# Cross-attention with two heads to a row group, and key chunks of 512 and a rest

### What does this kernel compute?

```python
# layer 0, head size 8 (B=16, T=256, H=16; cross_input is [16, 1601, 64])
qc = _heads(x @ Wcq + bcq)
kc = _heads(cross_input @ Wck + bck)
vc = _heads(cross_input @ Wcv + bcv)
attc = jnp.einsum('bhqd,bhkd->bhqk', qc, kc) * scale
y = y + jnp.einsum('bhqk,bhkd->bhqd', jax.nn.softmax(attc, axis=-1), vc)
...
# layer 1, head size 32 (H=16, y is the normalized context)
q = jnp.einsum('bsc,hcd->bhsd', xn, wq)
k = jnp.einsum('btc,hcd->bhtd', yn, wk)
v = jnp.einsum('btc,hcd->bhtd', yn, wv)
a = jax.nn.softmax(jnp.einsum('bhsd,bhtd->bhst', q, k) * D ** (-0.5), axis=-1)
o = jnp.einsum('bhst,bhtd->bhsd', a, v)
```

### What was edited?

In the small one, `place` gives each head a row group of 32 rows: two heads of a group in one row group, side by side in the free dimension, and the next two in the next row group. Each head has 26 rows, two for its maximum and 24 for the three products, for the maxima and the scores alike. The maxima matmuls go from 96 to 26 rows, the score matmuls from 98 rows by two heads of queries to 26 rows by one head; heads come in the order 0, 2, 1, 3. The last 66 keys make two jobs of two heads, where one job held four. Weights are loaded in permuted columns by more transfers, query rows hold zeros from a small tensor, and the next batch's keys are made one step earlier. In the large one, the maxima are taken over three chunks of 512 keys and one of 66, where there were four of 402.

```diff
-    MAX_AT = 96
-    GQ = NG if small else 1
+    ROW0, MAX_AT = (2, 0) if small else (0, 96)
+    ROWS = ROW0 + 3 * D if small else 98
+
+    def place(g, hh):
+
+        return (32 * (2 * (g % 2) + hh // 2), 2 * (g // 2) + hh % 2) if small else (0, hh)
...
+    turns = (0, 2, 1, 3) if small else (0, 1, 2, 3)
+    max_jobs = [(qt, (hh,), c) for c in range(3) for qt in range(QT) for hh in turns]
+    max_jobs += [(qt, heads, 3) for qt in range(QT) for heads in (((0, 1), (2, 3)) if small else ((0, 1, 2, 3),))]
+    NM = len(max_jobs)
+    EARLY, MAX_SLOTS = 6, 10
...
-    if small:
-        max_jobs = [(qt, (hh,), c) for c in range(3) for qt in range(QT) for hh in range(HG)]
-        max_jobs += [(qt, tuple(range(HG)), 3) for qt in range(QT)]
-    else:
-        max_jobs = [(qt, (hh,), c) for c in range(4) for qt in range(QT) for hh in range(HG)]
-    MW = -(-S // 4) + -(-S // 4) % 2
-    max_cols = [(chunks[c][0], BANK) if c < 3 else (S - REST, REST) for c in range(4)] if small else \
-        [(min(c * MW, S - MW), MW) for c in range(4)]
-    NM = len(max_jobs)
-    EARLY, MAX_SLOTS = 6 if small else 8, 10
...
-        Q_AT, KEYS_AT, VALUES_AT, UNIT_STEPS, VALUE_STEPS = 2, (0, 4), (0, 4), (1,), (2,)
+        Q_AT, KEYS_AT, VALUES_AT, UNIT_STEPS, VALUE_STEPS = 2, (0, 4), (0, 4), (0,), (2,)
...
-            n_load = 7 + 2 * HG
+            n_load = 30 + 2 * HG
...
-                    for i, pair in enumerate(products):
-                        sp.dma_start(KS[32 * i:32 * i + 32, slot, :, :].bitcast(F32),
-                                     k_parts[slot].rearrange("(g p) j n -> j p g n", g=NG)[pair[1]]
-                                     ).then_inc(k_stacked[0][slot], 16)
...
+                    for R in range(4):
+                        sp.dma_start(QS[32 * R:32 * R + 2, slot, :, :].bitcast(F32), zero_rows[:, :, :]
+                                     ).then_inc(q_stacked[slot], 16)
+                        for i, pair in enumerate(products):
+                            rows = slice(32 * R + ROW0 + D * i, 32 * R + ROW0 + D * (i + 1))
+                            for buf, scratch, of, landed in ((KS, k_parts, 1, k_stacked[0]), (QS, q_parts, 0, q_stacked)):
+                                sp.dma_start(buf[rows, slot, :, :].bitcast(F32),
+                                             scratch[slot].rearrange("(R c d) j n -> R j d c n", R=4, d=D)[R, pair[of]]
+                                             ).then_inc(landed[slot], 16)
...
+                            base, col = place(g, hh)
+                            rows = slice(base, base + (ROWS if small else MAX_AT))
+                            ins = mm(psA[:, slot, j * n:j * n + n], QS[rows, slot_q, col, qt * P:qt * P + P],
+                                     KS[rows, slot_k, col, a:a + n], start=True, stop=True)
...
-                    if small:
-                        for h0 in range(0, HG, 2):
-                            ins = mm(out[:, h0:h0 + 2, :], KS[0:MAX_AT + 2, slot_k, k % NG, a:a + n],
-                                     QS[0:MAX_AT + 2, slot_q, k % NG, h0:h0 + 2, :], start=True, stop=True)
-                    else:
-                        for hh in range(HG):
-                            ins = mm(out[:, hh, :], KS[0:MAX_AT + 2, slot_k, hh, a:a + n],
-                                     QS[0:MAX_AT + 2, slot_q, 0, hh, :], start=True, stop=True)
+                    for hh in turns:
+                        base, col = place(k % NG, hh)
+                        ins = mm(out[:, hh, :], KS[base:base + ROWS, slot_k, col, a:a + n],
+                                 QS[base:base + ROWS, slot_q, col, :], start=True, stop=True)
```

More of the change, by code:

```diff
@@ L1110, in cross_attention @@
         KP = sb("KP", [P, 2, S], F32R)
-        QS = sb("QS", [P, QR, GQ, HG, T], F32R)
+        QS = sb("QS", [P, QR, HG, T], F32R)
         KS = sb("KS", [P, 2, HG, S], F32R)
@@ L1129, in cross_attention @@
         k_parts = nc.dram_tensor(f"{name}_k_parts", [2, P, 2, S], F32, kind="Internal").ap() if small else None
+        zero_rows = nc.dram_tensor(f"{name}_zero_rows", [2, HG, T], F32, kind="Internal").ap() if small else None
         psA = ps("psA", [P, SLOTS, BANK])
@@ L1143, in cross_attention @@
         written = sem("parts_written")
+        zeros_written = sem("zero_rows_written") if small else None
         q_stacked = [sem("q_stacked0"), sem("q_stacked1")]
@@ L1160, in cross_attention @@
         if small:
-            n_load = 7 + 2 * HG
+            n_load = 30 + 2 * HG
             n_first, n_clear = 7, 8
-            K_DMAS, Q_DMAS = len(products), HG * len(products)
+            K_DMAS, Q_DMAS = HG * len(products), HG * (len(products) + 1)
         else:
@@ L1194, in _ @@
                 if small:
[L1195 to L1199, removed]
+                    for odd in range(2):
+                        for pair in range(2):
+                            first = 32 * (2 * odd + pair)
+                            for dst, src in ((wq[:, :], w["wq"]), (wk[0:CC, :], w["wk"]), (wk[CC:P, :], w["wk"])):
+                                load(dst[:, first:first + 32].rearrange("c (G m) -> c G m", G=2),
+                                     src.rearrange("c (G o E m) -> o E c G m", o=2, E=2, G=2)[odd, pair])
+                            for half in range(2):
+                                for n, src in ((0, w["bq"]), (1, w["bk"])):
+                                    load(bias[first + 16 * half:first + 16 * half + 16, n:n + 1],
+                                         src.rearrange("a (G o E m) -> G o E m a", o=2, E=2, G=2)[half, odd, pair])
+                    load(wv[0:CC, :], w["wv"])
+                    load(wv[CC:P, :], w["wv"])
                     for hh in range(HG):
@@ L1233, in stack_queries @@
                     for i, pair in enumerate(products):
-                        sp.dma_start(QS[D * i:D * i + D, q_slot, 0, :, :].bitcast(F32),
+                        sp.dma_start(QS[D * i:D * i + D, q_slot, :, :].bitcast(F32),
                                      part[pair[0]]).then_inc(q_stacked[slot], 16)
@@ L1288, in step @@
                             if small:
-                                stack_batch(at.u, at.made, unit_jobs + jobs, NG * KT * at.b + KT)
+                                stack_batch(at.u, at.made, unit_jobs + jobs, NG * KT * at.b + 1)
                             else:
@@ L1307, in _ @@
                     load_kv(1, 1)
+                    sp.dma_start(zero_rows[:, :, :], QS[0:2, 0, :, :].bitcast(F32)
+                                 ).then_inc(zeros_written, 16)
+                    sp.wait_ge(zeros_written, 16)
                 for u in range(AHEAD):
@@ L1585, in score_maxima, with maxima_rows @@
                         slot = take()
-                        a, n = max_cols[c]
+                        a, n = (chunks[c][0], BANK) if c < 3 else (S - REST, REST)
                         for j, hh in enumerate(heads):
-                            ins = mm(psA[:, slot, j * n:j * n + n],
-                                     QS[0:MAX_AT, slot_q, g if small else 0, hh, qt * P:qt * P + P],
-                                     KS[0:MAX_AT, slot_k, g if small else hh, a:a + n], start=True, stop=True)
+                            base, col = place(g, hh)
+                            rows = slice(base, base + (ROWS if small else MAX_AT))
+                            ins = mm(psA[:, slot, j * n:j * n + n], QS[rows, slot_q, col, qt * P:qt * P + P],
+                                     KS[rows, slot_k, col, a:a + n], start=True, stop=True)
                         ins.then_inc(full[slot], 1)
-                def maxima_rows(s):
+                def maxima_rows(s, g):
                     pe.wait_ge(max_ready, s + 1)
@@ L1597, in maxima_rows @@
                         slot = take()
-                        first = MAX_AT
+                        first = place(g, h0)[0] + MAX_AT
                         for hh in range(h0, h0 + HG // ROW_JOBS):
@@ L1680, in step @@
                         if q == ROWS_AT and at.next_step:
-                            rows = maxima_rows(at.s + 1)
+                            rows = maxima_rows(at.s + 1, (k + 1) % NG)
                         if q in PAIRS:
@@ L1746, in _ @@
                 score_maxima(0, 0, 0, max_jobs)
-                rows = maxima_rows(0)
+                rows = maxima_rows(0, 0)
                 if not small:
@@ L1769, in _ @@
                 if small:
-                    clear.link(nc.vector.memset(KS[MAX_AT:P, :, :, :].bitcast(F32), 1.0))
-                    clear.link(nc.vector.memset(QS[:, :, :, :, :].bitcast(F32), 0.0))
+                    clear.link(nc.vector.memset(KS[:, :, :, :].bitcast(F32), 1.0))
+                    clear.link(nc.vector.memset(QS[:, :, :, :].bitcast(F32), 0.0))
                     clear.link(nc.vector.memset(wo[:, :, :], 0.0))
@@ L1810, in take_maxima @@
                         job = ring.take()
-                        n = max_cols[c][1]
```

(7 more changed lines are left out.)

### What did one profiled run look like?

The page is one execution under the profiler, slowest core; times in us unless marked ns, Lnnn a source line. Parts: engine busy times, 40 slices in busy tenths (PEclk is TensorE's granted clock), DMA queues, the critical chain, the costliest instruction groups (busy, mean ns, idle before and its releaser), DMA issues. The chain is left out here.

```text
span 6020.5 us, 116856 instructions
## 1 busy us (share of the span) xinstructions
PE 4861.6 (81%) x39915; PEld 3075.0 (51%) x39915; DVE 3911.8 (65%) x8597; ACT 2703.9 (45%) x3488; POOL 1901.5 (32%) x1318
## 2 busy tenths in 40 slices
PE   5986999999999954169985599999999999997432
PEld 3653555555555543146653366655656666555212
DVE  5765877787877735656654566666666666663458
ACT  2442555555555522135442255555545555554220
POOL 1220000000000022224541266665656666564000
PEclk9996999999999966579987699999999999998765
DMA  1112121212121102177730333333433343331000
GB/s 59 59 41 69 41 70 36 70 36 70 36 70 36 33 4 54 34 161 164 164 84 1 80 100 100 99 97 97 104 95 98 99 101 101 99 98 34 4 0 14
DMA packets 318127, 423.19 MB, mean 70 GB/s; under 512 B 95110, under 2 KB 196363, under 8 KB 315531
## 3 DMA queue, kind: packets, MB, share of 16 engines
q1 hardware_dynamic: 316298, 409.38, 27.8%
q10 hardware_dynamic: 1280, 6.56, 0.4%
HBM read 160.55 MB, written 97.80 MB: 43 GB/s over the span
## 5 line engine op out<-in xcount | busy, mean ns | idle before, releaser
L1814 DVE TENSOR_REDUCE c_maxima<-c_psA 128x1 f32<-128x402 f32 (+2 forms) x3712 | 2101.8, 613 | 741.7 <-PE c_psA L1588 701.0
L1453 ACT ACTIVATE YT<-c_psS 128x1024 f32<-128x1024 f32 (+1 forms) x1664 | 1634.2, 1022 | 1335.7 <-PE c_psS L1618 682.7
L1588 PE MATMUL c_psA<-c_KS,c_QS 96*128 96x402 f32 (+2 forms) x4096 | 1274.1, 392 | 135.6 <-DVE c_KP L1791 57.3
L1369 POOL TENSOR_TENSOR c_sums<-c_sums,YT 128x1024 f32<-128x1024 f32 x448 | 1063.2, 2373 | 95.8 <-POOL c_sums L1369 76.3
L1588 PEld LDWEIGHTS c_psA<-c_KS,c_QS 96*128 96x128 f32 x4096 | 690.4, 191 | 606.1 <-issue 271.4
L1631 PE MATMUL c_psO<-YT,XO 128*32 128x256 f32 (+1 forms) x9984 | 771.5, 389 | 2.2 <-ACT YT L1453 1.8
L1618 PE MATMUL c_psS<-c_QS,c_KS 98*128 98x256 f32 (+1 forms) x3328 | 500.9, 288 | 13.8 <-issue 12.2
L1614 PE MATMUL c_psS<-c_QS,c_KS 98*128 98x512 f32 (+1 forms) x1664 | 495.5, 410 | 8.9 <-issue 8.6
L1618 PEld LDWEIGHTS c_psS<-c_QS,c_KS 98*128 98x128 f32 (+1 forms) x3328 | 446.9, 186 | 77.9 <-issue 61.7
L1631 PEld LDWEIGHTS c_psO<-YT,XO 128*32 128x32 f32 (+1 forms) x9984 | 234.7, 108 | 318.1 <-issue 204.4
L879 DVE TENSOR_REDUCE a_neg_max<-a_psA 128x2 f32<-128x512 f32 (+1 forms) x448 | 283.6, 686 | 114.9 <-PE a_psA L677 113.9
(11 more groups left out here) (288 smaller groups left out, 6082.2 us busy)
## 6 DMA issues: line engine op xcount, KB each, us to landing
c_KS<-c_KP SPq DMA_DIRECT2D x1536, 64.0 KB, 2.0
c_KS<-c_KP SPq DMA_DIRECT2D x768, 72.1 KB, 2.1
c_KS<-c_k_parts SPq DMA_DIRECT2D x48, 800.5 KB, 11.0
c_k_parts<-c_KP SPq DMA_DIRECT2D x16, 1601.0 KB
a_KS<-a_k_parts SPq DMA_DIRECT2D x48, 512.0 KB
a_QS<-a_q_parts SPq DMA_DIRECT2D x48, 512.0 KB
c_QS<-c_q_parts SPq DMA_DIRECT2D x192, 128.0 KB
c_q_parts<-c_QP SPq DMA_DIRECT2D x80, 256.0 KB
```

Source lines behind the costliest of these rows:

```text
L1369: nc.gpsimd.tensor_tensor(sums[:, :, :], before, E[:, (k * KT + q) % ER, :, :], ALU.add).then_inc(added, 1)
L1453: nc.scalar.activation(E[0:n, (k * KT + kt) % ER, :, :], psS[0:n, (k * KT + kt) % SR, :, :], ACT.Exp, scale=scale).then_inc(exped, 1)
L1588: ins = mm(psA[:, slot, j * n:j * n + n], QS[0:MAX_AT, slot_q, g if small else 0, hh, qt * P:qt * P + P], KS[0:MAX_AT, slot_k, g if small ...
L1814: nc.vector.tensor_reduce(maxima[:, qt, heads[0]:heads[0] + len(heads), c], src, AX.X, ALU.max).then_inc(free[job[0]], 1)
```

### How fast was the old version?

| | |
|---|---|
| time, median of 3 | 6029.72 us (6026.39 to 6031.32) |
| profiled execution, its time | 6022.2 us |
| its span | 6020.5 us |
| mean granted TensorE clock | 0.905 of full speed |
| busy over the span | PE 81%, DVE 65%, ACT 45%, POOL 32% |
| small cross-attention, 900 to 1200 us | PE busy 288.5 us, DVE 232.8, ACT 171.4, clock 0.99 |
| large cross-attention, 4000 to 5000 us | PE busy 940.0 us, DVE 651.9, ACT 526.3, POOL 612.6, clock 1.00 |

### What did the forecast say?

The prediction took TensorE to set the pace in the small cross-attention, with VectorE limiting the rest. From 6030 us it took 165 (small) and 25 (large) and added 5 (start): 5845 us, range 5740 to 5960.

### Did it help?

Change in run time: +5.4%.

The kernel after takes 6349.89 us (median of 4 runs, 6342.99 to 6362.15), the kernel before 6028.06 us beside it. The ratio is 1.0538, 95% interval 1.0519 to 1.0557: 322 us slower. The mean granted TensorE clock of the profiled execution is 0.781, where it was 0.905.

What follows compares the result with a forecast made beforehand.

Steps and rivals of the forecast that it cites:

- Nothing becomes cheaper by having fewer rows; the gain is overlap of neighbours.: Small cross-attention: maxima and score matmuls keep their columns and cost on 26 rows; overlap alone saves 2.6 us a step, 165 us.
- Overlap of row groups: Small cross-attention: neighbouring matmuls in different row groups overlap, saving 2.8 us (maxima) and 0.5 us (scores) a step before handshakes.
- The large cross-attention: 25 us expected: Large cross-attention: maxima matmuls in new chunks take 9.6 for 10.2 us a step, with 26 reductions instead of 32; some 25 us.
- The floor by VectorE: Small cross-attention: VectorE's 19.2 us a step plus 0.4 us for split reductions keep a step from falling below 20.5 us.
- The start: 5 us expected: Kernel start: 23 more loads and zero rows make it longer, about 5 us once.
- The other side: Small cross-attention: row groups don't overlap, and doubled score matmuls and short last jobs cost about 1 us a step; slower, 0.08.

### Why was the prediction wrong?

**The main cause: the clock.** In the small cross-attention TensorE's granted clock fell from 0.99 to 0.59 of 2.4 GHz (the window 900 to 1200 us), so between its two levels mostly the 1.2 GHz one. Giving the maxima and score matmuls of the old kernel 26 rows instead of 96 and 98, with every instruction, its order and its columns kept, took it from 6028.74 to 6992.8 us, with TensorE busy 99.7% at a clock of 0.53. The small stage alone grew from 1557.7 to 2520.7 us, 963.0 us. The changed kernel, with overlap and a clock of 0.59, takes 603.5 us of that back, to 1917.2 us, and the rest, 359.5 us, is the loss. Shown is that matmuls on fewer rows brought the low clock; whether by the count of rows or by the values that pass through them stays open.

**"Nothing becomes cheaper by having fewer rows; the gain is overlap of neighbours."** This is the step that failed. The sentence itself isn't contradicted: near full clock a maxima matmul of 66 columns was as long on 26 rows (281 ns, at 0.93 to 0.97, with extra matmuls added to the changed kernel) as on 96 in the old kernel (280 ns, at 0.99 to 1.00). But the sum behind it took the durations of the old trace, measured at a clock of 0.99 to 1.00, over to matmuls on 26 rows, and so put the clock at nothing. They became dearer, and with them everything else on TensorE: a P·V matmul (exponentials by values), untouched by the change, went from 72 to 117 ns of busy time. A step of the stage took 30.3 us where 22.1 were expected (24.7 less 2.6).

**Overlap of row groups.** The mechanism was right. Without overlap, on 26 rows in the old layout, a maxima matmul of 512 columns cost 414.2/784 = 528 ns of busy time at the low clock. In the changed kernel two of them, and four score matmuls beside them, take some 0.8 us from start to end, at a clock of 0.50:

```profile
1007.57 0.79 PE L1602 MATMUL c_psA<-c_KS,c_QS 26*128 26x512 f32 x2
1007.58 0.79 PE L1627 MATMUL c_psS<-c_QS,c_KS 26*128 26x256 f32 x4
```

The size was off, and in both parts. The prediction counted 2.6 us a step, 3.3 saved less 0.7 for handshakes. With the same extra P·V-like matmuls in the old and in the new kernel, which holds both clocks at 0.93 or more, the small stage took 1857.1 and 1756.7 us, 29.0 and 27.4 us a step: 1.6 us less. TensorE was busy 296.9 us of 300 in the old one and 267.8 in the new one (mean of five windows, 600 to 2100 us), which makes 28.7 and 24.5 us a step. So its busy time fell by 4.2 us, more than was counted, but its idle time grew from 0.3 to 2.9 us, where 0.7 had been allowed. Much of that is the wait for a ring slot: 92.5 us idle before the maxima matmuls in 1300 us, 77.2 of them ended by VectorE's reductions, where the old kernel had 4.3. The new kernel's clock was also still the lower one (0.93 to 0.97 against 0.98 to 1.00). If the new layout is worth these 100.4 us without the extra matmuls too, the low clock took some 460 us (359.5 + 100.4) from the stage, an estimate.

**The overlap as a cause of the low clock.** A rival. In the kernel with only the rows cut nothing more was made to overlap than before, and the clock was at its lowest, so the overlap isn't needed for it. Whether it lowers the clock in the changed kernel beside the rows can't be told from these runs.

**Waits as the cause.** The other rival. Four more matmuls for each key tile, on 128 rows and of no use to the result, made the changed kernel faster, 6186.38 us against 6349.89, with the clock at 0.93. The Trainium skill says in "TensorE: Matmul & The Clock Gate", Part 1, that throttling is the default state and that activity releases it. This run agrees with the second half: work was added, and the clock rose from 0.59 to 0.93. The busy share of the profile did not rise with it, 275.06 us of 300 in the changed kernel and 265.60 with the added work.

**The large cross-attention: 25 us expected.** The mechanism was right and the size was off: with chunks of 512, 512, 512 and 66 keys alone the kernel took 5968.06 us, 60.7 less than before. The prediction found 0.6 us a step in the matmuls and marked it down to 0.4; the step became 0.9 us shorter, of which the maxima matmuls gave 0.4 and less idle time before them 0.3; the last 0.2 was not traced. More than half of this gain came from outside the sum.

**The floor by VectorE.** This did not enter the sum. The reductions of 132 elements were put at about 325 ns "by the slope to 512", but the slope from 434 ns (264 elements) to 685 ns (512) gives some 300; they took 290. And 19.2 us and 0.4 us make 19.6 us a step, not 20.5.

**The start: 5 us expected.** It was 18.5 us later at the first P·V matmul. With four heads in a row group and the weights loaded in their own order the first P·V matmul came at 547.8 us, against 563.3 in the changed kernel: most of the delay, 15.5 us, goes with the transfers of permuted weights and biases and what they hold up.

**The other side.** The prediction gave 8% to slower, by way of row groups that don't overlap and twice the score matmuls, at 6075 us. Slower came by a way that was not in it. All together, by the traces: -58 from the large stage, +360 from the small one and +18 from its start give +320 of the 322 us measured.

### What carries over to other kernels?

In these kernels the rows that a matmul uses were part of what kept TensorE's clock up; count them. Before a tuned stage that runs at full clock moves to short contractions, ask what it would cost at the low one: here 24.3 us a step (1557.7/64) became 39.4 with short rows alone, and the overlap brought it back only to 30.0. Judge such a change by the granted clock of the stage first, and take an independent part (here the chunks of 512 keys, 0.9904) by itself, since its gain is hidden behind the other's loss.

### What was not expected of the hardware?

- A stage with TensorE 99.7% busy had a granted clock of 0.53 with matmuls on 26 rows, wandered from 0.70 to 0.97 on 64, and had 0.99 to 1.00 on 96 and 98.
- Added matmuls made a TensorE-bound kernel faster by 163.5 us. In the kernel before, with its full clock, the same matmuls cost 303.5 us (6324.94 against 6021.48).
- Matmuls on 26 rows overlapped when neighbours lay in different row groups, also when one is a maxima matmul and the other a score matmul: with one row group for each group of four heads, the small stage took 2048.2 us where 26 rows in the old layout took 2520.7.
- Within one stretch of 20 us the changed kernel got the full clock back and lost it again: 0.50 until 750 us, 1.00 from 752 to 764, 0.50 from 766 (windows of 2 us). Why it switched there stays open:

```profile
core 0: us, PE busy (x) PEld busy (x) DVE busy (x) ACT busy (x) POOL busy (x), PEclk, DMA share, GB/s
...
748.00:750.00 2.00, 2.00 (x20) 1.67 (x22) 0.11 (x1) 0.50 (x2) 0.00 (x0) 0.50 0.00 0
...
752.00:754.00 2.00, 1.72 (x23) 0.90 (x25) 2.00 (x4) 1.57 (x2) 0.00 (x0) 1.00 0.00 0
...
758.00:760.00 2.00, 1.66 (x20) 0.98 (x20) 0.97 (x2) 1.49 (x3) 0.00 (x0) 1.00 0.01 4
...
762.00:764.00 2.00, 1.59 (x25) 0.90 (x26) 1.82 (x4) 1.76 (x2) 0.00 (x0) 1.00 0.00 0
...
766.00:768.00 2.00, 2.00 (x18) 1.23 (x13) 1.86 (x4) 0.50 (x1) 0.00 (x0) 0.50 0.00 0
```
